# Feed-forward and projection steps shifted by one to two chunks, gate and up products in two banks

### What is the reference?

```python
# q: layernorm(x) projected; mask adds -1e6 where masked
logits = einsum('bqd,bmd->bqm', q, memories) + add_mask
weights = softmax(logits, axis=-1)
x = x + einsum('bqm,bmd->bqd', weights, memories)
...
def fp4_linear(x, w):
    return einsum('bsk,nk->bsn', fp4_quant_dequant(x), fp4_quant_dequant(w))
h = silu(fp4_linear(ln, w_gate)) * fp4_linear(ln, w_up)    # ln = layernorm(x); 128 -> 352
x = x + fp4_linear(h, w_down)                              # 352 -> 128
```

### Which lines change?

Steps of the attention part and of the feed-forward part get new numbers, so that they come later in the loop over chunks. The feed-forward part of a tile now reaches into chunk 0 of the tile after next. The gate and up products are issued one behind the other on TensorE, the up product into bank 5. The transposed weights have banks 2 and 3 in place of 2, 3 and 5, and a transpose waits for the low half of two chunks earlier.

```diff
         def early_turn(k):
-            return (None, 1, 2, 4, -1, 5, -1, 6)[k] if 0 <= k < 8 else -1
+            return (None, 1, 2, 3, 5, 7, -1, 8)[k] if 0 <= k < 8 else -1
...
-        TURN_BANKS = (2, 3, 5)
-
         def turned(n):
-            return PS[:, TURN_BANKS[n % 3], :]
+            return PS[:, 2 + n % 2, :]
...
-        def up_bank(t):
-            return 6 if t == NT - 1 else 7
+        UP_BANK = 5
+
+        def ffn_turn(t, c):
+            return (t - 1, c - 1) if c >= 1 else (t - 2, NC - 1)
...
 # ScalarE
-                if c == 5:      # attn_step: normalized rows, transposed
+                if c == 7:
-                if c == 6:      # attn_step: query
+                if c == 8:
-                if c == 3:      # ffn_step: xqT
+                if c == 4:
-                if c == 4:      # ffn_step: tanh of the gate
+                if c == 5:
-                if c == 9:      # ffn_step: hT
+                if c == 10:
-                    if t >= 1:
-                        ffn_step(t - 1, c - 1)
+                    row, step = ffn_turn(t, c)
+                    if row >= 0:
+                        ffn_step(row, step)
+            ffn_step(NT - 2, NC - 1)
...
 # VectorE (the loop and its end change in the same way)
-                if c == 2:      # attn_step: residual, moments
+                if c == 3:
-                if c == 4:      # attn_step: normalize
+                if c == 5:
-                if c == 7:      # attn_step: low half of the query
+                if c == 9:
-                if c == 5:      # ffn_step: (1 + tanh) * gate
+                if c == 6:
                 if c == 6:
                     dve.wait_ge(s_f6, 2 * t + 2)
                     dve.wait_ge(s_fg, t + 1)
-                    dve.scalar_tensor_tensor(fb[:, 1, :], fb[:, 0, :], 0.5, PS[:, up_bank(t), 0:FF], ALU.mult,
+                    dve.scalar_tensor_tensor(fb[:, 1, :], fb[:, 0, :], 0.5, PS[:, UP_BANK, 0:FF], ALU.mult,
-                if c == 11:     # ffn_step: residual
+                if c == 12:
...
 # TensorE (the loop and its end change in the same way)
-                if c == 5:      # attn_step: transpose of normalized rows
+                if c == 7:
-                if c == 6:      # attn_step: query product
+                if c == 8:
             def probs_T(t, c):
                 n = t * NC + c
-                if n >= 3:
-                    pe.wait_ge(s_pl, n - 2)
+                if n >= 2:
+                    pe.wait_ge(s_pl, n - 1)
...
             def ffn_step(t, c):
-                if c == 3:
+                if c == 4:
                     pe.wait_ge(s_f3, t + 1)
...
-                if c == 4:
+                if c == 5:
                     pe.wait_ge(s_f5, t + 1)
                     mm(PS[:, 7, 0:FF], xqT[:, :], wguT[:, 0, :]).then_inc(s_f6, 1)
-                    if t == NT - 1:
-                        mm(PS[:, up_bank(t), 0:FF], xqT[:, :], wguT[:, 1, :]).then_inc(s_f6, 1)
-                if c == 6 and t < NT - 1:
-                    pe.wait_ge(s_fg, t + 1)
-                    mm(PS[:, up_bank(t), 0:FF], xqT[:, :], wguT[:, 1, :]).then_inc(s_f6, 1)
-                if c == 9:
+                    if t >= 1:
+                        pe.wait_ge(s_fh, t)
+                    mm(PS[:, UP_BANK, 0:FF], xqT[:, :], wguT[:, 1, :]).then_inc(s_f6, 1)
+                if c == 10:
                     pe.wait_ge(s_f8, t + 1)
...
-                if c == 10:
+                if c == 11:
                     pe.wait_ge(s_f10, t + 1)
```

More of the change, by code:

```diff
@@ L997, in ffn_step @@
                     quantize(fb[:, 2, :], fb[:, 1, :], P, FF // BLOCK, s_f8, (1,))
-                if c == 11:
+                if c == 12:
                     dve.wait_ge(s_f11, t + 1)
                     dve.tensor_tensor(x_sb[:, t, :], x_sb[:, t, :], PS[:, 7, 0:D], ALU.add).then_inc(s_f12, 1)
-            attn_step(0, 7)
+            attn_step(0, 9)
             attn_rows(1)
```

### Where does the old version spend its time?

How to read it: one execution, slowest core, us unless ns; L and a number is a source line. 1 busy time by engine, 2 the same in 40 slices (tenths; PEclk the granted TensorE clock), 3 DMA queues, 4 the chain that set the end, 5 groups by cost and what they waited for, 6 DMA issues and landing times.

```text
span 600.5 us, 10777 instructions
## 1 busy us (share of the span) xinstructions
PE 500.3 (83%) x3903; PEld 305.6 (51%) x3903; DVE 456.5 (76%) x1024; ACT 335.1 (56%) x659; POOL 190.8 (32%) x289
## 2 busy tenths in 40 slices
PE   8279999999999999646679977897779777897887
PEld 6126333333333333212558865676657666776776
DVE  6889989888888885660567778876887778788674
ACT  4717878777787878625156735363264442647420
POOL 6800235444445433726643132202221122210000
PEclk9759999999999999958999988987799879899899
DMA  9984300330060000900565332231332412410000
GB/s 247 270 235 82 80 3 2 72 90 2 3 157 4 2 3 3 253 0 2 169 197 178 115 106 71 85 106 49 111 100 59 130 45 75 119 36 1 6 7 4
DMA packets 26664, 49.27 MB, mean 82 GB/s; under 512 B 3996, under 2 KB 15716, under 8 KB 26036
## 3 DMA queue, kind: packets, MB, share of 16 engines
q1 hardware_dynamic: 25860, 47.87, 28.4%
q0 software_dynamic: 224, 0.54, 0.3%
q10 hardware_dynamic: 528, 0.18, 0.1%
HBM read 43.67 MB, written 4.72 MB: 81 GB/s over the span
## 4 chain that ended last, share of the span: by engine, by line
PE 57%; DVE 31%; issue 5%; POOL 3%; DMA 3%; ACT 2%; DVEq 0%; SPq 0%; ACTq 0%; POOLq 0%
PE banks L1032 37%; PE banks L1144 9%; PE banks L1289 6%; DVE banks L804 5%; DVE logits L919 4%; DVE fa L970 2%; PE banks L1155 1%; DVE fa L969 1%; DVE fb L971 1%; DMA operands<-query_parts 1%; DVE fa L965 1%; PE banks L1037 1%; DMA operands<-in_ctx 1%; DVE mem L313 1%; DVE pT L934 1%
## 5 line engine op out<-in xcount | busy, mean ns | idle before, releaser
L668 ACT ACTIVATE probs<-banks 128x512 f32<-128x512 f32 x288 | 159.1, 600 | 47.8 <-PE banks L1032 42.2
L804 DVE CUSTOM_DVE_ANT_0 banks<-banks,decay 128x1024 f32<-128x1024 f32 x128 | 154.6, 1247 | 24.6 <-PE banks L1032 23.8
L1032 PE MATMUL banks<-operands 112*128 112x512 bf16 (+4 forms) x736 | 149.2, 335 | 21.3 <-DMA operands<-query_parts 14.0
L1032 PEld LDWEIGHTS banks<-operands 115*128 115x128 bf16 (+1 forms) x736 | 56.2, 99 | 128.1 <-ACT probs L668 54.5
L919 DVE CUSTOM_DVE_ANT_0 logits<-banks,mring 128x512 f32<-128x512 f32 (+1 forms) x102 | 67.8, 667 | 40.3 <-issue 22.7
L516 POOL TENSOR_SCALAR_AFFINE_SELECT probs<-probs 128x128 f32<-128x128 f32 x128 | 44.8, 356 | 111.0 <-ACT probs L668 109.3
L1032 PE MATMUL banks<-mem,pT 128*128 128x128 f16 (+1 forms) x918 | 69.1, 227 | 8.4 <-DVE pT L934 7.8
L543 POOL TENSOR_SCALAR mring<-mring 128x1024 f32<-128x1024 int32 (+1 forms) x55 | 54.6, 993 | 64.2 <-DMA mring<-in_mask_BxSxS_ik 61.3
L1144 PE MATMUL banks<-probs,v_ext 128*32 128x512 f32 x512 | 69.8, 618 | 4.0 <-POOL probs L516 3.3
L1032 PEld LDWEIGHTS banks<-mem,pT 128*128 128x128 f16 (+1 forms) x918 | 56.0, 102 | 28.0 <-issue 13.0
L689 ACT ACTIVATE pT<-banks 128x512 f16<-128x512 f32 (+1 forms) x78 | 45.2, 580 | 41.1 <-PE banks L1289 40.6
(11 more groups left out here) (194 smaller groups left out, 631.1 us busy)
## 6 DMA issues: line engine op xcount, KB each, us to landing
mring<-in_mask_BxSxS_ik SPq DMA_DIRECT2D x47, 512.0 KB, 3.6
operands<-key_parts SPq DMA_DIRECT2D x24, 192.0 KB
operands<-query_parts SPq DMA_DIRECT2D x21, 192.0 KB
key_parts<-operand_parts SPq DMA_DIRECT2D x10, 256.0 KB, 3.3
operands<-in_ctx SPq DMA_DIRECT2D x3, 832.0 KB, 7.9
query_parts<-operand_parts SPq DMA_DIRECT2D x4, 384.0 KB, 5.3
mring<-in_mask_BxSxS_ik SPq DMA_DIRECT2D x8, 130.0 KB, 2.0
operands<-shift_parts SPq DMA_DIRECT2D x48, 4.0 KB, 1.7
```

Source lines behind the costliest of these rows:

```text
L668: act.activation(probs[:, to, :], PS[:, u % 3, :], ACT.Exp).then_inc(s_p, 1)
L804: dve.tensor_tensor_reduce(out=rows, in0=rows, in1=decay[:, off:off + S], scale=1.0, scalar=-3.0e38, op0=ALU.mult, op1=ALU.max, accum_out= ...
L1032: return pe.matmul(o, a, b, start=start, stop=stop, skip_group_check=alone)
```

### What were the times without the change?

| | |
|---|---|
| time, median of 3 runs | 603.62 us (599.86 to 604.81) |
| profiled execution, its own time | 602.6 us |
| span of its trace | 600.5 us |
| TensorE (PE) busy | 500.3 us, 83% |
| VectorE (DVE) busy | 456.5 us, 76% |
| ScalarE (ACT) busy | 335.1 us, 56% |
| GpSimd (POOL) busy | 190.8 us, 32% |
| mean granted TensorE clock, share of full | 0.923 |

### Faster or slower?

Faster: a run takes 2.5% less time than it did.

The kernel after takes 587.39 us (median of 4 runs, 586.68 to 588.51) against 603.28 us before (median of 4 runs, 599.86 to 604.81): a ratio of 0.9746, 95% interval 0.970 to 0.9792, so 15.9 us or 2.5% faster. The profiled execution has a span of 586.0 us against 600.5 us.

What follows compares the result with a forecast made beforehand. In cross-attention neither TensorE nor VectorE was taken as full: they stop each other. The terms were summed to about −2 us, within run scatter, giving 601.5 us, 8 in 10 between 592 and 610.

Steps and rivals of the forecast that it cites:

- long waits gathered into one: Before the transposes: stalls gathered there lower TensorE's clock a chunk more each, some 1.3 us for ten stalls: 616 us.
- The stall should mostly move to another instruction: Cross-attention: TensorE's waits for rounded rows, within 31.4 us over five tiles, mostly move to the next transpose of weights.
- moving the residual: Hidden rows: attention residual and moments, 0.94 us, go behind the rounding, into VectorE's idle time; −1 to −4 us, four tiles.
- Two turn banks: Rounded input: TensorE restarts behind the low half, not beside it; about 0.5 us later per tile, +3.5 us over seven.
- The last tile: Tile without logits: gate and up together end a short wait of VectorE, estimated at −2 us.
- the late residual: At the end of the kernel: the residual, now later, adds 0.3 us.

### Why was the prediction wrong?

**The cause.** A forecast of no change (601.5 us, 592 to 610) met 587.39 us. The gain comes from the hunk that renumbers the attention steps: made alone in the kernel before, it gave 581.95 us against 601.24 us, and put back alone in the kernel after, it gave 607.98 us. It moves the attention residual and its moments from in front of VectorE's FP4 rounding of the hidden rows to behind it. TensorE's wait for that rounding falls from 4.15 us to 1.71 us (one tile of each kernel), and TensorE's granted clock no longer drops from 1.00 to 0.50 in tile after tile. Over three full loops with equal matrix work, 117.75 us before and 102.78 us after, TensorE's own instructions take 10.5 us less at a clock of 1.00 in place of 0.87, and its idle time is 4.5 us less. What the drops cost was also measured by itself: with dummy transposes in TensorE's two long waits and no step moved, the kernel before took 586.79 us instead of 601.33 us, 14.5 us less.

**The step that failed: the sum has no term for the clock.** The prediction added up where TensorE would wait, and put the clock at nothing; it named the clock only as a danger, long waits gathered into one, at 616 us. But the clock was already low in the kernel before, 0.80 between 410 and 440 us, and what brought TensorE shorter waits also brought the clock back: 10.5 of the 15.0 us that three loops gained.

**"The stall should mostly move to another instruction": right for the waits.** TensorE's idle time over the three loops is 23.6 us before and 19.1 us after, so four fifths of it stayed, most of it now at the transpose of weights. That is no reason for no change. Before, TensorE did nothing for 4.15 us in one piece at the hidden rows, and at the input it waited 1.58 and 1.91 us with 0.84 us of work between; at both the clock went to 0.50. After, the longest wait is 1.9 us, and the clock stayed at 1.00 from 385 us on. The length of a wait does not settle it alone: in the kernel after the clock fell behind a wait of 1.89 us that ended at 351.93 us, and not behind one of 1.89 us that ended at 422.35 us. What else decides was not measured. The Trainium skill, "TensorE: Matmul & The Clock Gate", Part 1, says that activity releases the clock and that it has two levels; the trace agrees, with 0.50 and 1.00 and nothing steady between them. The same section puts the penalty of the ramp, the slow time while the clock is being released, at under 1% of a typical kernel's span. That is said of one ramp; here the clock fell again in tile after tile, and that cost 14.5 of 601.3 us, 2.4%.

**The term that was mis-sized: moving the residual, put at −1 to −4 us over four tiles.** The four tiles were right: the trace puts −17.2 us into the four loops that have attention steps, and +0.5 us into the three that have none. The size was too small for the waits as well as for the clock. VectorE's stretch ahead of TensorE shrinks by more than the 0.94 us of residual and moments. GpSimd waits for those moments, and its mask pieces follow in program order, so before they ran beside the last two operations of the rounding, which took 1.24 us each; now they run behind it, and the two take 0.53 us each. The prediction allowed perhaps 1 us net for both effects together. They are 0.94 + 2 × 0.71 = 2.4 us a tile, as much as the wait fell (4.15 to 1.71 us), and 9.4 us over four tiles. A run agrees in size: with the clock held at 1.00 by dummy transposes, the kernel with the attention steps put back took 598.8 us, 11.4 us more than the kernel after, though the dummies' own cost is in it. No run parts the two effects, or the residual from the other attention steps that the hunk moves with it. The Trainium skill, "SBUF — State Buffer", Who interferes with whom, says that a VectorE operation on two tensors, both in SBUF, contends with GpSimd's reads; the trace agrees, with 1.24 us against 0.53 us for the same operation.

**Two turn banks, put at +3.5 us.** With the other numbers new, three banks and the up product apart gave 576.37 us, 11.0 us below the kernel after. In three full loops that kernel has the same busy time of TensorE and 4.7 us less idle time, so the two banks and the paired product cost waits. VectorE too waits less there for the mask pieces that GpSimd converts, 1.2 us against 5.3 us. With the feed-forward steps on their old numbers, two banks and the paired product cost nothing that can be seen: 581.32 us against 581.95 us with the attention hunk alone. So the sign was right, but the cost hangs on the step numbers, and why it does was not settled. The feed-forward numbers pay about 5.6 us with three banks (581.95 to 576.37 us) and cost 6.1 us with two (581.32 to 587.39 us); the intervals of both pairs of ratios overlap a little, so these two sizes are rough.

**The last tile, put at −2 us, and the late residual, put at +0.3 us.** The loop of the last tile, which has no logits, took 22.33 us against 23.40 us, 1.1 us less. But with the attention steps alone renumbered it took 21.75 us, so the paired gate and up products are not shown to be the source. The end took 0.2 us longer, as said.

**The sum itself.** The four terms as stated (+3.5, −1 to −4, −2, +0.3) add up to between +0.8 and −2.2 us, so "about −2 us" is their far end. The slip is small beside the missing term.

### What carries over to other kernels?

Where TensorE's granted clock falls in a steady loop, compare its busy time and its idle time over equal work, not its waits over an equal stretch of time: the faster kernel fits more work into the stretch. Look at the waits ahead of each fall, the longest ones first; filling them with dummy transposes tells in one run what the clock costs (here 14.5 us). Work of VectorE that TensorE does not wait for at that moment belongs behind the work that it does wait for, and what that work releases on GpSimd has to be followed too, since it can land on VectorE's critical stretch. A change of several parts should be tried part by part: here one hunk alone gave some 19 us, and the kernel with all new numbers but three turn banks was 11.0 us faster than the whole change.

### What was not expected of the hardware?

- 38 dummy transposes a tile (3.01 us for 26 of them at full clock) made the kernel before 2.4% faster, by keeping TensorE's clock at 1.00. They hardly lengthened the waits that they filled: over three loops idle time and dummies together are 24.4 us, against 23.6 us idle without them.
- One tile of the kernel after still has a drop (residual of tile 0 to that of tile 1): it takes 36.25 us, with the clock at 0.50 from 354 to 360 us, and the next takes 34.16 us at 1.00. With the attention steps alone renumbered, tiles with a drop take 33.9 us, and one without takes 32.35 us. So one such drop costs some 1.5 to 2 us of a tile.
- The same operation of VectorE on 128 x 352 elements takes 0.53 us alone and 1.24 us while GpSimd converts a mask piece.
